# Windowed attention: one product for a pair's two heads, through a block-diagonal value matrix; second attention in pairs of units

## The diff under test

The values of a window now lie in v_block, 128 rows (64 keys of each head) by the columns of both heads, with zeros where a head's rows meet the other head's columns. One product of 128 x 32 with 128 columns takes the place of two of 64 x 32 with 64 columns. The result is in the order of the heads, so that the scaling of the output reads and writes in that order. The zeros are set once in buffer 0 by GpSimd and copied by two DMAs to buffer 1. The second attention's loop takes units in steps of two.

```diff
--- before.py
+++ after.py
@@ -95,7 +95,7 @@
         products, qk, square = sb("products", [P, 4, 2, CHUNK]), sb("qk", [P, 4, CHUNK]), sb("square", [P, 4, CHUNK])
         norm2, rnorm = sb("norm2", [P, 2, 4, 8]), sb("rnorm", [P, 2, 4, 8])
         qT, kT = sb("qT", [P, PAIRS, P]), sb("kT", [P, PAIRS, W + T])
-        v, v_window = sb("v", [P, 2, INNER]), sb("v_window", [P, 2, WINDOWS, CHUNK])
+        v, v_block = sb("v", [P, 2, INNER]), sb("v_block", [P, 2, WINDOWS, INNER])
         top, probs = sb("top", [P, 2, H]), sb("probs", [P, 2, 2 * CHUNK])
         total, rtotal = sb("total", [P, 2, H]), sb("rtotal", [P, 2, H])
         pT, o_rows, oT = sb("pT", [P, PAIRS, P]), sb("o_rows", [P, INNER]), sb("oT", [P, PAIRS, P])
@@ -114,7 +114,7 @@
 
         k1T = (qk, square)
         v1 = products[:, :, :, :].rearrange("p c a n -> p (c a n)").rearrange("p (t n) -> p t n", n=INNER)
-        spare = v_window[:, :, :, :].rearrange("p a w n -> p (a w n)")
+        spare = v_block[:, :, :, :].rearrange("p a w n -> p (a w n)")
         here = QUERIES
         q1T = [v[:, :, :].rearrange("p a n -> p (a n)")[:, j * QUERIES:(j + 1) * QUERIES] for j in range(PAIRS - 1)] + [spare[:, 0:QUERIES]]
         o1T = tail[:, (DEPTH - 1) % 2, 0:PAIRS * QUERIES].rearrange("p (j n) -> p j n", n=QUERIES)
@@ -251,23 +251,26 @@
                 first_weights(4, 5)
                 layer_tail(0)
                 scales(1)
+                sp.wait_ge(S["set_up"], 10)
+                for z in range(2):
+                    rows, other = slice(E * z, E * z + E), slice((1 - z) * CHUNK, (2 - z) * CHUNK)
+                    sp.dma_start(v_block[rows, 1, :, other], v_block[rows, 0, :, other]).then_inc(D["stored"], 16)
                 layer_tail(1)
-                sp.wait_ge(S["set_up"], 9)
 
                 def window_values(s):
 
-                    t, dst = s % TILES, v_window[:, s % 2]
+                    t, dst = s % TILES, v_block[:, s % 2]
                     after(sp, weighed[1], s - 1)
                     for z in range(2):
                         part = slice(z * CHUNK, (z + 1) * CHUNK)
                         sp.wait_ge(v_kept[z], s + 1)
                         for w in range(WINDOWS):
                             if w:
-                                sp.dma_start(dst[E * z:E * z + 2 * W, w, :], v[W * (w - 1):W * (w + 1), s % 2, part]).then_inc(v_in[s % 2], 16)
+                                sp.dma_start(dst[E * z:E * z + 2 * W, w, part], v[W * (w - 1):W * (w + 1), s % 2, part]).then_inc(v_in[s % 2], 16)
                             else:
                                 if t:
-                                    sp.dma_start(dst[E * z:E * z + W, w, :], v[P - W:P, (s - 1) % 2, part]).then_inc(v_in[s % 2], 16)
-                                sp.dma_start(dst[E * z + W:E * z + 2 * W, w, :], v[0:W, s % 2, part]).then_inc(v_in[s % 2], 16)
+                                    sp.dma_start(dst[E * z:E * z + W, w, part], v[P - W:P, (s - 1) % 2, part]).then_inc(v_in[s % 2], 16)
+                                sp.dma_start(dst[E * z + W:E * z + 2 * W, w, part], v[0:W, s % 2, part]).then_inc(v_in[s % 2], 16)
 
                 for s in range(SLOTS):
                     i, t = s // TILES, s % TILES
@@ -277,6 +280,8 @@
                         if i + 1 < DEPTH:
                             scales(i + 1)
                         tail_piece(i + 1, 0)
+                    if s == 1:
+                        sp.wait_ge(D["stored"], 32)
                     window_values(s)
                     for c in ((2, 3, 0), (1, 4, 5), (), ())[t]:
                         next_weights(i, c)
@@ -291,7 +296,7 @@
                 for h in range(2):
                     sp.wait_ge(S["c_normed"], 3 + h)
                     sp.dma_start(out[:, half_columns(1, h)], L["c_out"][:, half_columns(1, h)]).then_inc(D["stored"], 16)
-                sp.wait_ge(D["stored"], 32)
+                sp.wait_ge(D["stored"], 64)
 
             @block.tensor
             def _(pe):
@@ -384,13 +389,11 @@
                     if g == 0:
                         pe.wait_ge(v_in[s % 2], 16 * v_dmas(s))
                         claim("s", S["o_scaled"], s + 1)
+                    values = v_block[:, s % 2].rearrange("p w (z j e) -> p w j z e", z=2, e=E)
                     for pair in range(4 * g, 4 * g + 4):
                         for w in range(WINDOWS):
-                            for z in range(2):
-                                rows = slice(E * z, E * z + E)
-                                last = nc.tensor.matmul(ps_s[W * w:W * w + W, z * CHUNK + E * pair:z * CHUNK + E * pair + E], pT[rows, pair, W * w:W * w + W],
-                                                        v_window[rows, s % 2, w, E * pair:E * pair + E],
-                                                        start=True, stop=True, tile_position=(E * z, W * w), skip_group_check=True)
+                            last = nc.tensor.matmul(heads(ps_s[W * w:W * w + W, P * pair:P * pair + P]), pT[:, pair, W * w:W * w + W], values[:, w, pair, :, :],
+                                                    start=True, stop=True, tile_position=(0, W * w), skip_group_check=True)
                     last.then_inc(weighed[g], 1)
 
                 def turn_output(s, g):
@@ -564,19 +567,23 @@
 
                 def attention1():
 
-                    for u in range(PARTS + 2):
+                    for u in range(0, PARTS + 2, 2):
                         if u < PARTS:
                             score1(u)
-                        if u == PARTS + 1:
-                            total_last((TILES - 1,))
-                        if u >= 2:
+                            score1(u + 1)
+                        if u == PARTS:
+                            total_last(range(TILES - 1))
+                        if u:
                             weigh1(u - 2)
                         if u == PARTS:
-                            total_last(range(TILES - 1))
-                        if u % TILES == 3 and u > TILES:
+                            total_last((TILES - 1,))
+                        if u:
+                            weigh1(u - 1)
+                        if u % TILES == 2 and u > TILES:
                             total1(u // TILES - 1)
-                        if u % TILES == 1 and u > 2 * TILES:
+                        if u % TILES == 2 and u > 2 * TILES:
                             out_projection1(u // TILES - 2)
+                    out_projection1(PAIRS - 2)
                     out_projection1(PAIRS - 1)
 
 
@@ -1020,9 +1027,7 @@
                     dve.wait_ge(weighed[1], s + 1)
                     dve.wait_ge(S["rtotal_done"], s + 1)
                     after(dve, o_turned[1], s)
-                    dst = o_rows[:, :].rearrange("p (j z e) -> p z j e", z=2, e=E)
-                    nc.vector.tensor_tensor(dst, ps_s[:, :].rearrange("p (z j e) -> p z j e", z=2, e=E),
-                                            rtotal[:, s % 2, :].rearrange("p (j z) -> p z j", z=2).unsqueeze(3).to_broadcast([P, 2, PAIRS, E]), ALU.mult).then_inc(S["o_scaled"], 1)
+                    nc.vector.tensor_tensor(heads(o_rows[:, :]), heads(ps_s[:, :]), rtotal[:, s % 2, :].unsqueeze(2).to_broadcast([P, H, E]), ALU.mult).then_inc(S["o_scaled"], 1)
 
                 def add_attention(s):
                     dve.wait_ge(out_mm[1], s + 1)
@@ -1251,10 +1256,10 @@
                     nc.gpsimd.memset(scaled_x[:, 0:1], 0.0).then_inc(S["set_up"], 1)
                     nc.gpsimd.memset(kT[:, :, 0:W], 0.0).then_inc(S["set_up"], 1)
                     nc.gpsimd.memset(ones[:, :], 1.0).then_inc(S["set_up"], 1)
-                    nc.gpsimd.memset(v_window[:, 0, 0, :], 0.0)
                     for k, value in enumerate(EPS):
                         last = nc.gpsimd.memset(eps[:, k:k + 1], value)
                     last.then_inc(S["set_up"], 1)
+                    nc.gpsimd.memset(v_block[:, 0, :, :], 0.0).then_inc(S["set_up"], 1)
 
                 def keep_input(t):
                     pool.wait_ge(S["ln_rstd"], t + 1)
```

## The program it belongs to

```python
# x: (4, 512, 128); DEPTH = 6, HEADS = 16, DIM_HEAD = 64, WINDOW = 32
def local_attention(q, k, v):
    ...
    bk2, bv2 = (look(bk), look(bv))          # each window with the one before it
    ...
    sim = jnp.einsum('bhwie,bhwje->bhwij', bq, bk2) * QK_SCALE
    sim = jnp.where(mask, -jnp.finfo(sim.dtype).max, sim)
    attn = jax.nn.softmax(sim, -1)
    out = jnp.einsum('bhwij,bhwje->bhwie', attn, bv2)
    ...
# second attention (over all 512 tokens)
sim = jnp.einsum('bhid,bhjd->bhij', q, k)
sim = jnp.tanh(sim / SOFTCLAMP) * SOFTCLAMP
sim = sim * DIM_HEAD ** (-0.5)
attn = jax.nn.softmax(sim, axis=-1)
out = jnp.einsum('bhij,bhjd->bhid', attn, v)
```

## Baseline

| | |
|---|---|
| time, median of 3 runs | 571.85 us (571.62 to 575.21) |
| time of the profiled execution | 571.9 us |
| its span on the slowest core | 570.1 us (cores: 562.8 to 570.1 us) |
| TensorE matmul (PE) busy | 495.9 us, 87%, 8964 records |
| TensorE weight load (PEld) busy | 397.5 us, 70%, 8964 records |
| VectorE (DVE) / ScalarE (ACT) / GpSimd (POOL) busy | 426.1 / 422.5 / 316.2 us |
| chain that ended last | PE 76%, issue 8%, DVE 8%, ACT 4%, DMA 2% |
| instructions, all engines | 21993 |

### One profiled run, no edit

The page is one execution under the profiler, slowest core; times in us unless marked ns, Lnnn a source line. Parts: engine busy times, 40 slices in busy tenths (PEclk is TensorE's granted clock), DMA queues, the critical chain, the costliest instruction groups (busy, mean ns, idle before and its releaser), DMA issues.

```text
span 570.1 us, 21993 instructions; the slowest of 8 cores (562.8 to 570.1 us)
## 1 busy us (share of the span) xinstructions
PE 495.9 (87%) x8964; PEld 397.5 (70%) x8964; DVE 426.1 (75%) x734; ACT 422.5 (74%) x868; POOL 316.2 (55%) x300
## 2 busy tenths in 40 slices
PE   4457988998988999998999998899899887689996
PEld 1335877897877888887888897788788654434444
DVE  3588789798889889989989998798898443113445
ACT  2345787887877878878988888788687677487764
POOL 4377588466676568764686667685561000355520
PEclk9999999999899999999999999899999999699996
DMA  7644311443224442334443342443323000000000
GB/s 166 195 98 121 100 43 47 124 131 96 57 78 136 132 105 74 92 107 120 106 115 90 102 131 64 111 142 89 88 70 93 3 2 0 0 2 0 1 1 9
DMA packets 27746, 46.21 MB, mean 81 GB/s; under 512 B 5120, under 2 KB 7040, under 8 KB 27648
## 3 DMA queue, kind: packets, MB, share of 16 engines
q1 hardware_dynamic: 27648, 44.82, 28.9%
HBM read 20.29 MB, written 0.13 MB: 36 GB/s over the span
## 4 chain that ended last, share of the span: by engine, by line
PE 76%; issue 8%; DVE 8%; ACT 4%; DMA 2%; SPq 1%; POOL 0%; DVEq 0%; ACTq 0%
PE ps_f L410 8%; PE ps_f L433 6%; PE ps_s L391 6%; PE ps_s L368 5%; PE ps_gg L400 4%; PE ps_gg L340 4%; PE ps_gg L341 4%; PE ps_gg L342 4%; PE ps_o L348 3%; PE ps_gg L348 3%; PE ps_gg L378 3%; PE ps_f L446 3%; DVE products L981 2%; DMA raw<-in_wqkv 2%; PE ps_o L340 2%
## 5 line engine op out<-in xcount | busy, mean ns | idle before, releaser
L1293 POOL TENSOR_TENSOR qk<-qk,rnorm 128x512 f32<-128x512 f32 x96 | 98.5, 1046 | 112.5 <-ACT rnorm L710 112.5
L1287 POOL TENSOR_TENSOR qk<-products 128x512 f32<-128x512 f32 x96 | 122.0, 1281 | 10.1 <-DVE products L981 10.1
L981 DVE TENSOR_TENSOR products<-ps_gg,table 128x1024 f32<-128x1024 f32 x72 | 85.7, 1215 | 5.9 <-ACT square L701 5.9
L659 ACT ACT_TABLE_LOAD x53 | 68.0, 1283 | 1.7 <-PEq L1412 0.7
L987 DVE TENSOR_REDUCE norm<-square 128x8 f32<-128x512 f32 x96 | 65.0, 678 | 0.7
L1267 POOL TENSOR_TENSOR w_split<-raw,w_split 128x512 fp32r<-128x512 f32 x36 | 46.0, 1289 | 22.3 <-ACT w_split L683 22.3
L391 PE MATMUL ps_s<-v_window,pT 64*32 64x64 f32 x3072 | 39.5, 225 | 13.9 <-issue 13.6
L391 PEld LDWEIGHTS ps_s<-v_window,pT 64*32 64x32 f32 x3072 | 33.9, 105 | 23.9 <-issue 22.9
L701 ACT ACTIVATE square<-ps_gg 128x512 f32<-128x512 f32 x72 | 43.0, 598 | 9.7 <-PE ps_gg L342 9.7
L368 PE MATMUL ps_s<-kT,qT 64*32 64x64 f32 x3072 | 38.0, 224 | 13.1 <-issue 13.1
L340 PE MATMUL ps_gg<-w_split,xs_high 128*128 128x512 f32 x96 | 44.1, 460 | 4.2 <-DVE products L981 4.1
(11 more groups left out here) (208 smaller groups left out, 1254.1 us busy)
## 6 DMA issues: line engine op xcount, KB each, us to landing
v_window<-v SPq DMA_DIRECT2D x144, 128.0 KB
raw<-in_wqkv SPq DMA_DIRECT2D x42, 256.0 KB, 4.0
tail<-in_tail SPq DMA_DIRECT2D x24, 272.0 KB, 4.3
v_window<-v SPq DMA_DIRECT2D x84, 64.0 KB
qks<-in_qks SPq DMA_DIRECT2D x6, 128.0 KB, 4.6
tail<-in_last SPq DMA_DIRECT2D x4, 176.0 KB, 2.8
rope<-in_rope SPq DMA_DIRECT2D x1, 512.0 KB, 8.4
probs<-in_x SPq DMA_DIRECT2D x1, 256.0 KB, 2.8
```

Source lines behind the costliest of these rows:

```text
L659: nc.scalar.preload_act_table_set(name)
L981: nc.vector.tensor_tensor(products[:, c, :, :].rearrange("p k (h e) -> p k h e", e=E), heads(bank_of[c]).unsqueeze(1).to_broadcast([P, 2, ...
L1287: nc.gpsimd.tensor_tensor(split(qk[:, c, :]), split(products[:, c, 0, :]), split(products[:, c, 1, :])[:, :, ::-1, :], ALU.add).then_inc(a ...
L1293: nc.gpsimd.tensor_tensor(part, part, rnorm[:, s % 2, c, :].unsqueeze(2).to_broadcast([P, 8, E]), ALU.mult).then_inc(scaled[c], 1)
```

## Expected

The prediction took TensorE to bound the layer loop (76% of the span, 8% on issue). About 3 us gained in the loop and 5 us in the second attention made about 8 us less: 564 us, range 555 to 577 us.

## Timing with the edit

The kernel now needs 3.2% less time.

The changed kernel takes 555.38 us (median; 554.26 to 557.48), the kernel before 573.53 us in the same comparison: a ratio of 0.968, 95% interval 0.9616 to 0.9744. It is 18 us faster; 564 us were predicted, in a range of 555 to 577 us.

A forecast was written before the change was run, and what follows sets the result against it.

The forecast's parts named there:

- The gain of the loop: Layer loop: 11 us of waits for issue saved against 8 us of longer weighing bursts, about 3 us gained.
- The burst gets longer: Weighing of the values: 64 wider records take 1.95 us a slot against 1.61 us, adding 8 us over 24 slots.
- The rival in which the column groups don't overlap: Weighing: weight load and product don't overlap across four column groups, burst 3.2 us, about 594 us; no separate chance given.
- The waits for issue should mostly go, 11 of 13.6 us: Before the weighing: half the instructions fill the same time, so 11 of 13.6 us of TensorE's waits go.
- The second attention, 5 us: Second attention: pairs halve TensorE's changes between row-split scores and column-split weighing; a unit falls from 1.43 to 1.28 us, 5 us less.
- The start: Start of the kernel: the larger memset and the two copies lie beside idle time, with no cost put in the sum.

## Looking back

### Why the prediction was right, and where its steps were wrong

The prediction said 564 us, 8 us less than before; the kernel came out 18 us faster. Its direction and its main mechanism held; two terms were mis-sized in opposite directions, so that the errors partly cancelled, and the measured 555.4 us still lies only just inside the range of 555 to 577 us. The gain of the loop was forecast at 3 us; on core 2, 15.9 of the 17.2 us by which its span fell lie between the loop's first variance product and the first score of the second attention.

- **Main cause of the measured outcome.** TensorE stopped for want of instructions in its two dense bursts of tiny products, the scores and the weighing of the values; halving the instructions of the weighing removed its stops and half of the time of those in the scores. Each of the 147 waits for issue of the kernel before, on eight cores between 60 and 460 us, ended 1.15 to 1.62 us after a packet of the instruction queue had ended. On the profiled cores, from 60 to 460 us, sixteen waits of 25.0 us became four of 6.9 us. With every new product cut in two again, and all else of the change kept, the waits were back (17, 22.4 us) and the kernel took 574.0 us against 574.8 us of the kernel before. With the kernel before reordered, so that the same number of instructions stood in thinner bursts, the waits before the small products were 1.1 to 2.8 us a core; that kernel took 592.8 us all the same, for other waits and a longer busy time.
- **The burst gets longer: right.** From a full-width record's 122 ns and four column groups at once, 1.95 us instead of 1.61 us a slot of 128 tokens was forecast, 8 us over 24 slots. It took 1.95 us, and the weighing's busy time went from 39.5 to 47.1 us. The rival in which the column groups don't overlap, 594 us, did not come true.
- **"The waits for issue should mostly go, 11 of 13.6 us": the term was too small.** All 13.6 us before the weighing went. What the step left out is the scores: their instructions did not change, but their waits fell from 13.1 to 6.9 us. The stops stand at fixed places of the program; with 128 instructions fewer in each slot, the places at which a new block of instructions begins pass through the scores' burst another way, and fewer fall near its end: on core 6 the four stops that are left stand three slots apart, after 101, 100, 99 and 109 records of the burst. How many stops the scores keep is thus partly a matter of how the slots fall against the blocks. That a stop keeps its count from the start of the program was seen in the reordered kernel (after 5423 records there, 5424 before); why the changed kernel keeps four and not another number was not tested by a run.
- **The second attention, 5 us: wrong.** The prediction took a mean of 1.43 us a unit for the price of changing between two kinds of tile position. But plain units took 1.22 to 1.38 us, little or nothing more than ScalarE's 1.22 us for tanh and exp, and the mean was raised by units of 1.65 to 1.85 us that have the product of the sums or the output projection between them. Nor did it follow a pair through both engines: the next scores stand behind a weighing that waits for the exp just made. The stretch shrank by 0.6 us, and with single units put back the kernel took 556.05 us, ratio 0.9669 beside 0.968.
- **The clock: not in the sum.** The prediction priced a stop at its length alone. In the kernel before, the granted clock fell to 0.50 (1.2 instead of 2.4 GHz) three times in the loop of core 2, each time just after a stop of 1.7 to 2.1 us; in the changed kernel it fell once on core 6. On core 2 a slot with no wait took 15.4 us, and the three slots with such a stop and such a fall took 19.2 to 19.9 us.
- **The start: right.** The larger memset and the two copies of 512 KB cost nothing that shows: the first variance product of the loop came at 68.4 us before and 67.1 us after on core 2.

The sum on the profiled cores: 13.6 + 6.2 us of waits less, 7.6 us of burst more, 0.6 us in the second attention, 12.8 us, of the 16.3 us by which the span fell. For the rest the traces offer only estimates. On core 2 before, a slot without a wait took 15.4 us and one with a wait of 1.44 us took 17.3 us, some 0.4 us more than the wait shown; twelve waits fewer at some 0.4 us would be about 5 us. Two stretches fewer at half the clock would be about 3 us: the slots that have one are 1.8 to 2.3 us longer than their waits, or 1.4 to 1.9 us without that 0.4 us. Together that is more than the rest; against it, a slot without a wait grew from 15.4 to 15.8 us or more, which is somewhat more than the 0.34 us of the longer burst. No run isolated these terms.

### What to carry to other kernels

Where a matmul group of tiny products shows idle time "issue" in the middle of a run, look at whether it stands after the same number of records on every core, and whether a packet of the instruction queue ended shortly before TensorE went on (1.15 to 1.62 us here); if both hold, the supply of instructions is the likely cause, and fewer, wider products can pay even when they stream zeros and take longer in themselves. Look at the granted clock behind such stops too: a stop can cost more than its length. Before the stages around a burst are reordered to thin it out, count what each moved stage waits for: here, the new waits (24.9 us) were as long as the stops had been, and the kernel took 18 us more. In a loop that two engines share, follow one full turn through both of them before pricing a saved switch, and do not take for the price of a switch a mean over turns that hold other work.

### What the runs showed of the hardware that was not expected

- The supply of instructions can be a limit of TensorE in unrolled code: bursts of 128 records with their weight loads, 1.6 us where nothing breaks them, are broken by stops that show as 0.7 to 2.2 us each on core 2. The same 8964 records in thinner bursts had 1.8 to 4.5 us of such waits a core, against 24 to 26 us.
- A stop ends a nearly fixed time after an instruction packet, in the kernel before: 147 of 147 waits for issue ended 1.15 to 1.62 us after the end of a 16.4 KB packet of the instruction queue.
- A stop can cost clock: all 22 falls of the granted clock to 0.50 in the loop of the kernel before (eight cores) came within 1.7 us after a stop of 1.4 to 2.3 us. In the reordered kernel, the three falls there were came at waits of 1.6 us for VectorE instead.
- The stops are tied to the program: the kernel before and the one with each new product cut in two have the same number and order of products on TensorE and stop after the same 101 records in the scores of slot 14, on all eight cores of both, though tile shapes and data in the weighing differ.
- A 32-column product over all 128 rows costs in four column groups a quarter of the full-width one, 30 ns of 122 ns a record. Filling both row halves is not free beside the kernel before: 128 records of 64 columns took 1.61 us on half of the rows each and, in the kernel with each new product cut in two, 1.99 us on all of them.
